# Full-size attention: separate semaphores for the transposing transfers of the high and of the low exponentials

### What is the reference?

```python
def _attention(x):
    B, C, H, W = x.shape
    xf = x.reshape(B, C, H * W)
    scores = jnp.einsum('bcn,bcm->bnm', xf, xf)
    attn = jax.nn.softmax(scores, axis=-1)
    out = jnp.einsum('bnm,bcm->bcn', attn, xf)
    return out.reshape(B, C, H, W)
...
for scale in (4, 2, 1):
    block = _avg_pool(x, scale)
    block = _attention(block)
    block = jax.image.resize(block, (B, C, H, W), method='bilinear')
    out = out + block
```

### What was edited?

The two transfers of a half now signal semaphores of their own, `s_eht` and `s_elt`. PE waits for both. ScalarE waits for the transfer of the high part alone before it writes `eh` again, and, for each piece, for GpSimd's subtraction of the same piece of the tile before, which reads `eh`. GpSimd waits for the transfer of the low part alone before it writes `el`. The order of the instructions on each engine is the same.

```diff
-        s_et = [sem(f"{tag}_exp_turned{i}") for i in range(2 * PARTS)]
+        s_eht = [sem(f"{tag}_exp_high_turned{i}") for i in range(2 * PARTS)]
+        s_elt = [sem(f"{tag}_exp_low_turned{i}") for i in range(2 * PARTS)]
...
         def turned(r, par):
-            return 16 * (r - par) + 32
+            return 8 * (r - par) + 16
         def turned_before(r, par):
-            return 16 * (r + par)
+            return 8 * (r + par)
...
                 if j == 0:
                     wait(pe, s_vt[part], 32 * (b + 1))
-                    wait(pe, s_et[slot], turned(r, par))
+                    wait(pe, s_eht[slot], turned(r, par))
+                    wait(pe, s_elt[slot], turned(r, par))
...
             if off == 0 and not is_first(b, i, 0):
-                wait(act, s_et[(1 - par) * PARTS + part], turned_before(r, par))
+                wait(act, s_eht[(1 - par) * PARTS + part], turned_before(r, par))
+            if not is_first(b, i, 0):
+                wait(act, s_el, (r - 1) * EXN + j + 1)
             src = s_sb[:, par, j * EXPW:(j + 1) * EXPW]
...
             if off == 0 and not is_first(b, i, 0):
-                wait(pool, s_et[(1 - par) * PARTS + part], turned_before(r, par))
+                wait(pool, s_elt[(1 - par) * PARTS + part], turned_before(r, par))
...
                             wait(sp, s_eh, ready)
-                            sp.dma_start_transpose(et[:, 0, slot, :, :], eh[:, part, :]).then_inc(s_et[slot], 16)
+                            sp.dma_start_transpose(et[:, 0, slot, :, :], eh[:, part, :]).then_inc(s_eht[slot], 16)
                             wait(sp, s_el, ready)
-                            sp.dma_start_transpose(et[:, 1, slot, :, :], el[:, part, :]).then_inc(s_et[slot], 16)
+                            sp.dma_start_transpose(et[:, 1, slot, :, :], el[:, part, :]).then_inc(s_elt[slot], 16)
```

### What does the profiler show before the change?

How to read it: one execution, slowest core, us unless ns; L and a number is a source line. 1 busy time by engine, 2 the same in 40 slices (tenths; PEclk the granted TensorE clock), 3 DMA queues, 4 the chain that set the end, 5 groups by cost and what they waited for, 6 DMA issues and landing times. The chain is left out here.

```text
span 5839.8 us, 72585 instructions
## 1 busy us (share of the span) xinstructions
PE 5072.8 (87%) x22870; PEld 2672.6 (46%) x22870; DVE 4725.9 (81%) x6531; ACT 3539.7 (61%) x4252; POOL 4648.8 (80%) x2131
## 2 busy tenths in 40 slices
PE   6999899899899898999999897882679889899897
PEld 3444444444444444444444444530446556566565
DVE  7999999999999999999999997005876776766664
ACT  4666676676666666666665663000557767677676
POOL 6999999999999999999999995001457667577675
PEclk8999999999999999999999999795889999999999
DMA  5555555555555555555555552492689999999999
GB/s 181 190 197 197 191 192 197 188 197 193 189 198 193 191 197 193 192 198 195 192 201 196 191 200 104 202 408 42 157 143 188 182 171 188 164 184 189 183 187 209
DMA packets 1402945, 1102.02 MB, mean 189 GB/s; under 512 B 1211194, under 2 KB 1221074, under 8 KB 1394772
## 3 DMA queue, kind: packets, MB, share of 16 engines
q1 hardware_dynamic: 1398232, 1097.96, 66.4%
q10 hardware_dynamic: 4478, 1.25, 0.2%
HBM read 780.67 MB, written 21.09 MB: 137 GB/s over the span
## 5 line engine op out<-in xcount | busy, mean ns | idle before, releaser
L853 POOL TENSOR_TENSOR mamba_state<-mamba_state,mamba_c_row 128x1024 f32<-128x1024 f32 x1024 | 2402.2, 2366 | 87.9 <-DVE mamba_state L818 87.1
L703 PE MATMUL mamba_y_ps<-mamba_state,ident 128*128 128x512 f32 x4096 | 1956.2, 606 | 107.2 <-POOL mamba_state L853 106.6
L818 DVE TENSOR_TENSOR_SCAN mamba_state<-mamba_decay,mamba_b_ps 128x1024 f32<-128x1024 f32 x768 | 1756.0, 2286 | 152.5 <-ACT mamba_decay L788 65.4
L1986 POOL TENSOR_TENSOR l3s_el<-l3s_s_sb,l3s_eh 128x1024 f16<-128x1024 f32 x512 | 1090.4, 2142 | 516.2 <-ACT l3s_s_sb L1971 510.3
L703 PEld LDWEIGHTS mamba_y_ps<-mamba_state,ident 128*128 128x128 f32 x4096 | 766.7, 191 | 866.4 <-issue 619.4
L1994 DVE TENSOR_SCALAR_CACHE_REDUCE l3s_s_sb<-l3s_s_ps 128x512 f32<-128x512 f32 x1024 | 706.2, 691 | 408.2 <-PE l3s_s_ps L1930 386.6
L804 DVE TENSOR_TENSOR mamba_b_ps<-mamba_dtu,mamba_b_ps 128x1024 f32<-128x1024 f32 x768 | 927.5, 1208 | 4.2 <-PE mamba_b_ps L691 3.8
L1943 PE MATMUL l3s_o_ps<-l3s_vt,l3s_et 128*128 128x257 f16 x4096 | 813.1, 277 | 97.6 <-DMA l3s_et<-l3s_el 77.7
L788 ACT ACTIVATE mamba_decay<-mamba_dt,mamba_A 128x1016 f32<-128x1016 f32 x768 | 854.1, 1136 | 13.1 <-DVE mamba_state L818 6.4
L1970 ACT ACTIVATE l3s_eh<-l3s_s_sb,l3s_shift 128x1024 f16<-128x1024 f32 x512 | 585.5, 1144 | 418.0 <-DMA l3s_et<-l3s_el 312.7
L691 PE MATMUL mamba_b_ps<-mamba_bc,mamba_pick 128*128 128x512 f32 x1536 | 641.4, 499 | 143.3 <-DVE mamba_state L818 143.3
(11 more groups left out here) (330 smaller groups left out, 5953.0 us busy)
## 6 DMA issues: line engine op xcount, KB each, us to landing
mamba_c_row<-mamba_c_rows SPq DMA_DIRECT2D x1024, 512.0 KB, 3.7
mamba_b_row<-mamba_c_rows SPq DMA_DIRECT2D x256, 512.0 KB, 5.1
l_ring_a<-in_L_conv_W SPq DMA_DIRECT2D x28, 1024.0 KB, 10.9
l2b_ring_b<-in_L_conv_W SPq DMA_DIRECT2D x26, 1024.0 KB, 10.9
l_ring_a<-in_L_conv_W SPq DMA_DIRECT2D x14, 704.0 KB, 12.7
l2b_ring_b<-in_L_conv_W SPq DMA_DIRECT2D x13, 704.0 KB, 12.7
l_ring_a<-in_L_conv_W SPq DMA_DIRECT2D x14, 640.0 KB, 12.1
l2b_ring_b<-in_L_conv_W SPq DMA_DIRECT2D x13, 640.0 KB, 12.1
```

The costliest lines, as they stand in the source:

```text
L703: last = nc.tensor.matmul(y_ps[:, half(h)], C["ident"][:, :], state[:, s % STATES, half(h)], start=False, stop=(s == S - 1))
L818: nc.vector.tensor_tensor_scan(state[:, s % STATES, :], by, add, 0.0, ALU.mult, ALU.add).then_inc(s_scan, 1)
L853: nc.gpsimd.tensor_tensor(state[:, s % STATES, :], state[:, s % STATES, :], c_row[:, s % C_ROWS, :], ALU.mult).then_inc(s_hc, 1)
L1986: nc.gpsimd.tensor_tensor(el[:, part, off:off + EXPW], s_sb[:, par, j * EXPW:(j + 1) * EXPW], eh[:, part, off:off + EXPW], ALU.subtract).t ...
```

### How long did it take before?

| what | value |
|---|---|
| time, median of three | 5842.68 us |
| the profiled execution | 5841.63 us, span 5839.8 us |
| PE busy | 5072.8 us (87%) |
| DVE, ACT, POOL busy | 4725.9, 3539.7, 4648.8 us |
| ACT, high exponential (L1970), 512 times | 585.5 us busy; 418.0 us idle ahead of it, 312.7 us of that ended by the transfer of `el` |
| ACT, exponential in place (L1971), 512 times | 582.2 us busy |
| POOL, subtraction (L1986), 512 times | 1090.4 us busy, 2142 ns each; 516.2 us idle ahead of it, 510.3 us of that ended by ACT |
| PE, values (L1943), 4096 times | 97.6 us idle ahead of it, 77.7 us of that ended by the transfer of `el` |

### What was expected?

The prediction took a ring of waits, with no engine full, to bound full-size attention at 11.42 us a tile. Winning 0.33 us in each of 128 tiles, 42 us, less about 6 us for added waits, gave 5806 us, range 5770 to 5832.

### Faster or slower?

About level: a run takes 0.49% less time than it did.

The changed kernel takes 5814.08 us (median of five runs, 5810.69 to 5816.7) against 5842.68 us: 28.6 us less, a ratio of 0.9951 (95% interval 0.9939 to 0.9964). The profiled execution took 5816.31 us, its span is 5814.5 us.

What follows compares the result with a forecast made beforehand.

Steps and rivals of the forecast that it cites:

- the wait was on the path: Full-size attention: the low transfer released ScalarE at 4725.07 though the shift was ready at 4724.46, 0.61 us earlier.
- only part of the idle time is won: ScalarE's 0.61 us earlier start is not all won each tile, since the shift itself hangs on PE.
- 11.09 us a tile: Full-size attention: stretches of 10.76 and 11.42 us together span two tiles, giving 11.09 us each against 11.42.
- the term of 0.33 us for each of 128 tiles, 42 us: Gain in full-size attention from tiles taking 11.09 us instead of 11.42, counted for all 128 tiles.
- 10.76 us for the first of these stretches: Time from PE beginning its values at 4713.70 to the shift, in the ring across two tiles.
- 11.42 for the last two: ScalarE's start to PE's next but one values: exponentials, subtraction and transfer, the last 4.56 us the low transfer.
- The 6 us taken off for the added waits: Estimated cost of the new waits on ScalarE and PE, about 6 us off the 42 us gain.
- the forecast's two terms together, 36 us: The 42 us won over 128 tiles, less about 6 us for the added waits.
- The forecast's bound by PE's own 10.5 us a tile: Eight PE scores steps of 1.31 us need 10.5 us a tile, allowing a gain of at most about 115 us.
- The way to the other side: Earlier transfers collide, low one 6.21 us instead of 4.56: 0.83 us lost a tile, about 5905 us; slower's chance 0.05.

### Why was the prediction right, and which term was too large?

The main cause: in the kernel before, ScalarE could not write the high exponentials of the first half of the keys until the low transfer of the tile before had landed, and that closed a ring of one tile (exponentials, subtractions, low transfer, exponentials) of 11.42 us, the longest there was. The change opened it, and the time fell by 28.6 us, to the next limit: a ring of two tiles (PE's values with the scores between them, shift, exponentials, subtractions, low transfer, and PE's values two tiles later) of 22.3 us, 11.17 us a tile. With the wait for the low transfer put back for the first half alone, in the changed kernel, the time was 5845.8 us, that of the kernel before beside it (5843.4 us, ratio 1.0007, 0.9998 to 1.0017); put back for the second half alone it was 5819.7 us, near the 5814.1 us of the change.

**That the wait was on the path, and its removal makes the kernel faster: right.** The low transfer ended ScalarE's idle time ahead of the first exponential in 114 of 128 tiles before and in none after, where VectorE's shift ends it in 122 and the profile names GpSimd's subtraction in 6.

**That only part of the idle time is won, since a ring of two tiles stands just behind: right.** The forecast was 11.09 us a tile for it. Measured, it is 22.25 us for two tiles in an undisturbed stretch, 11.13 us each, and 11.17 us in the mean. With GpSimd's second subtraction of each tile cut by half, which shortens this ring and leaves the size and number of the transfers as they were, the changed kernel took 5772.6 us. With the second and the fourth cut by half, one in each half of the keys, the kernels before and after took 5770.0 and 5766.4 us: with the rings of one tile shortened, the change is worth 3.7 us, and the intervals overlap.

**The size: the term of 0.33 us for each of 128 tiles, 42 us, was too large; it measured 0.254 us in 114 tiles, 29.0 us.** Two things make the difference. First, the sum let ScalarE start the instant the shift ended; it starts 0.13 us later in one tile and 0.20 us in the next. The Trainium skill, page "Perfetto Trace Analysis", section "Per-engine timelines", places the passing on of a semaphore outside the span that the profile shows for an instruction; the gap of 0.13 us between the two rows agrees. In the 61 ordinary tiles of the changed kernel whose low transfer PE waited for, the ring is in the mean 10.73 us from PE's values to the shift's end, 0.18 to ScalarE's start, 6.84 to the issue of the low transfer and 4.59 to PE's values, 22.34 us in all, 11.17 us a tile. The forecast had 10.76 us for the first of these stretches and 11.42 for the last two (11.43 measured), both good to 0.03 us although they came from a single pair of tiles, and nothing for the gap. That takes 0.08 of the 0.33 us a tile, about 9 us. Second, 13 of the 127 steps lie at image starts and take 17 to 25 us before and after (250.5 and 249.5 us in sum), so 114 tiles and not 128 can win, which is worth the other 5 us or so.

**The 6 us taken off for the added waits: of the right kind, and the time cannot tell its size.** The run with all of the added waits and the old release of the first half took 2.4 us more than the kernel before, with an interval from 1.2 us less to 9.9 us more, so neither 0 nor 6 us is excluded. The rows show a small cost. In that run ScalarE started 0.17 us after the low transfer's landing, where it was 0.08 us in the kernel before (medians of 112 tiles each). In the changed kernel it starts 0.13 or 0.20 us after the shift's end, and 0.12 us in the kernel with the shared wait and both subtractions cut by half, in the tiles that the shift releases there. Once in a ring of two tiles, 0.18 against 0.12 us is 0.03 us a tile, some 3 to 4 us in 114 tiles, an estimate. This cost is already inside the 29.0 us. So the forecast's two terms together, 36 us, stand against 28.6 us measured, and the forecast of 5806 us ended 8 us low. The forecast's bound by PE's own 10.5 us a tile comes to 118 us by its own numbers, not 115, and nothing rests on it.

**The way to the other side, a low transfer slowed to 6.21 us by transfers that crowd: it did not come.** The low transfer took a median of 4.5 us to land before and after, and that of the first half, in the ordinary tiles, 5.6 us at most before and 5.5 after. The Trainium skill, page "DMA: Bandwidth & Descriptors", section "Latency and other measured facts", puts a transposing transfer at 261 GB/s in one layout and about 350 to 400 GB/s in the contiguous case. By those figures there was much room, an estimate. The trace shows less: from 4720 to 4980 us the queue moved 191 GB/s in the changed kernel, and of the 25 slices of 1 us from 4550 to 4575 us, the 20 filled by transposing transfers stand at 195 to 224 GB/s. That was still room enough, as the changed kernel with one subtraction cut by half shows: 198 GB/s over the same stretch, and 5772.6 us.

### What carries over to other kernels?

When a buffer of one generation sits between two engines and a transfer, a shared semaphore ties the first writer to the slowest reader of both parts; split it, but size the gain by the next ring, not by the idle time. Here 271 us of idle time ahead of the tiles' first exponentials had this wait as its end, and 29 us were won, because the next ring was only 0.25 us a tile shorter. List every ring a wait closes, one for each buffer. With the subtraction shortened in the first half of the keys alone, the kernel with the shared wait stayed 21 us above the one with separate waits; shortened in both halves, 3.7 us. The twin ring held most of the difference.

### What did the runs show that was not expected?

In the changed kernel tiles alternate, 11.77 and 10.48 us, where they were 11.3 to 11.4 us each before. A ring of two tiles fixes only the sum of two steps (22.25 us); in the short step PE does not wait for a transfer and runs at its own 10.5 us, and the long one carries the whole wait (0.83 us ahead of its values at 4550.47, 0.90 us at 4572.79). So a single step, read from the trace, tells little about such a kernel, and two together tell its pace.

The added waits looked free, as each was met long before. But ScalarE passed them in 0.09 us more behind a release that came last (0.17 against 0.08 us, with the old wait put back). Here a wait that was already met still lengthened the ring in which it stood.

In the changed kernel with the shortened subtraction, the profile puts the end of some of ScalarE's idle time down to GpSimd's subtraction (2.36 us at 4566.58), although that start follows the shift as closely as the others; the run with both subtractions shortened has no such row, at 351 us put down to the shift in all 128 tiles. The name of a releaser that came at nearly the same moment as another is not evidence of a new wait.
